# One merged load for the small tables, scale tables and first gathers ahead of the value product, and the residual product behind the fourth gate/up product

## The chip, the cores and the metric

The kernel runs on all 8 cores of one Trainium2 chip. Each core computes one batch element of 128 tokens; the cores exchange nothing. The metric is the device time of the slowest core in microseconds (us). An execution also has a span, from a core's first instruction to its last, which is a little shorter than its time.

## The reference

Per batch element, with x and ctx of 128 x 512 in float32:

```
x   = x + tanh(g0) * attention(key=ctx, value=ctx, query=layernorm(x))    # softmax over 128 x 128 scores
ln2 = layernorm(x)
Wg, Wu (512 x 1376), Wd (1376 x 512) = scales[g_idx] * (w4 - (z4[g_idx] + 1))   # 4-bit weights, 8 in an int32
out = x + tanh(g1) * ((silu(ln2 @ Wg) * (ln2 @ Wu)) @ Wd)
```

## The kernel before

Every engine runs a list of instructions that is written out by hand, in order, with semaphores between the engines. There is no scheduler: the order of the lines is the order on the engine, and an engine whose next instruction waits does nothing else.

**Loads.** SyncE issues eight loads in a row: ctx, x, `consts` (55 KB: row numbers, group counts, the two gates), `ints` (77 KB: group indices, shifts, masks, packed zeros), the scales (124 KB, into part 0 of `scale_parts`), then the packed gate/up words of three column chunks (`words`; chunk 0 is 352 columns wide, 352 KB; chunks 1 and 2 are 512 wide) and the down words.

**Attention.** TensorE (PE) turns x and the centred ctx (`ctx_c`); ScalarE (ACT) copies them out of PSUM; PE multiplies them into `score_ps`. VectorE (DVE) takes the negated maximum (L505) and scales it into the exp bias (L508); ACT takes the exp (L606); DVE normalises `probs` (L512, L515). Then PE adds ctx_c times probs to the product of `x_c` and the identity, already in PSUM: that is the transposed new x (`x2T`), copied out half by ACT (L612), half by DVE (L519). The same residual not transposed comes from one more product, probs times ctx (L797, the residual or value product); DVE adds x to it (`x2`, L524) and takes the second layernorm's statistics. Mean and variance are applied later, so the gate/up products need only `x2T`.

**Scales by gathers.** A weight's scale depends on its group index. GpSimd (POOL) writes three bf16 parts of the scales into `to_turn` (L291 to L295), PE turns that into tables (`turn_tables`, L756), ACT copies each to SBUF (`copy_table`, L566). DVE makes one-hot rows of the indices (`hot_gu` L383, `hot_down` L391); PE turns these too (L782, L812) and ACT copies them (`pick_gu` L608). A gather (`gather(n)`, L662, L658) is one product of a one-hot with a table; its result is the scale of every element of one weight tile, in one of four PSUM banks (`RING` = 4). DVE unpacks the words (L408) and forms a weight tile as (byte - 8) * gathered scale (`weight(n)`, L430). Of chunk 2 and four down tiles ACT copies the gathered scales and POOL multiplies (`form_late`). Gather n waits until the tile of gather n - 4 was formed.

**Products.** `project(j)` (L680) is one of 24 gate/up products, in the order chunk, k-tile, gate or up; the first eight are those of chunk 0. A bf16 table of zero points (POOL, L306 to L326, turned in `turn_zero_table`) is multiplied by token sums: `sum_tokens` multiplies `hot_sum` (POOL, L301) by x2T, DVE splits the sums into parts (`sum_split`, L467 and L470), and product 9 may not start before the first split has been made. After that come the gating, the turned hidden rows, the down products (L729) and the store in two halves.

## Time and profile before

| | |
|---|---|
| median of 3 runs | 61.19 us (61.03 to 61.19) |
| the profiled execution: time, span of its slowest core | 61.08 us, 59.5 us |
| spans of the 8 cores | 58.5 to 59.5 us |
| PE busy | 53.5 us (90%) |
| DVE / POOL / ACT busy | 34.6 / 27.3 / 23.7 us |
| bytes moved by DMA | 3.56 MB |

The page is of core 7, the slowest. A busy share is over the whole span, and this kernel has stretches with different limits: loads and statistics until about 8.6 us, the softmax until 12.4 us, weights and products after that. The chain of what ended last tells them apart better than the shares.

### The profile page before, as it was taken

The numbers are of one execution on the slowest core, as the hardware profiler recorded it, in microseconds if no ns is written. First come the engines' busy times: TensorE is split into PE (matmuls) and PEld (weight loads), VectorE is DVE, ScalarE is ACT, GpSimd is POOL, SyncE is SP. The second block draws the span as 40 slices with busy tenths as digits, with TensorE's granted clock in tenths as the row PEclk, the third lists the DMA queues.
The fourth block names the chain that finished last, engine by engine and source line by source line (L and its number), as shares of the span: only waits on it lengthen the run. The fifth ranks groups of instructions, "written<-read, shape, count | busy, mean of one in ns | idle before, by whom it ended". The sixth has DMA issues, their size and how long they took to land.

```text
span 59.5 us, 1044 instructions; the slowest of 8 cores (58.5 to 59.5 us)
## 1 busy us (share of the span) xinstructions
PE 53.5 (90%) x263; PEld 31.6 (53%) x263; DVE 34.6 (58%) x67; ACT 23.7 (40%) x45; POOL 27.3 (46%) x55
## 2 busy tenths in 40 slices
PE   0999949789999999989999999999999999999910
PEld 0668828674466663132432252452776889776500
DVE  1008952799999995994597979796047000060330
ACT  1800461672032896949599993002250004000000
POOL 2990160598791569795939999940000000000000
PEclk9999999999999999999999999999999999999996
DMA  0597899894000000000000000000000000000022
GB/s 0 139 262 142 236 294 286 278 344 198 6 11 0 0 6 0 0 0 6 0 0 0 0 0 0 11 0 0 0 0 0 0 0 0 0 0 0 0 88 88
DMA packets 1589, 3.56 MB, mean 60 GB/s; under 512 B 304, under 2 KB 816, under 8 KB 1456
## 3 DMA queue, kind: packets, MB, share of 16 engines
q1 hardware_dynamic: 1440, 3.38, 20.2%
q10 hardware_dynamic: 144, 0.13, 0.6%
q8 instruction: 2, 0.03, 0.2%
q14 instruction: 3, 0.02, 0.2%
HBM read 3.24 MB, written 0.26 MB: 59 GB/s over the span
## 4 chain that ended last, share of the span: by engine, by line
PE 83%; DVE 6%; issue 3%; ACT 1%; DVEq 0%; ACTq 0%
PE psum L680 31%; PE psum L729 18%; PE psum L702 8%; PE psum L718 5%; PE psum L662 4%; PE psum L709 2%; PE psum L775 2%; PE psum L792 2%; PE psum L797 2%; DVE sum_left L470 2%; PE psum L658 2%; PE psum L696 2%; PE psum L687 1%; PE psum L764 1%; DVE probs L515 1%
## 5 line engine op out<-in xcount | busy, mean ns | idle before, releaser
L680 PE MATMUL psum<-w_gu,x2T 128*128 128x512 f32 (+1 forms) x48 | 21.6, 569 | 0.0
L680 PEld LDWEIGHTS psum<-w_gu,x2T 128*128 128x128 f32 x48 | 8.1, 189 | 6.7 <-issue 5.8
L729 PE MATMUL psum<-w_down,hiddenT 128*128 128x256 f32 x44 | 11.0, 391 | 0.0
L346 POOL TENSOR_TENSOR w_gu<-late_words,w_gu 128x512 f32<-128x512 bf16 x8 | 9.2, 1173 | 2.3 <-ACT late_words L581 2.3
L430 DVE SCALAR_TENSOR_TENSOR w_gu<-words,psum 128x352 f32<-128x352 uint8 (+1 forms) x16 | 8.8, 595 | 2.3 <-PE psum L662 2.3
L729 PEld LDWEIGHTS psum<-w_down,hiddenT 128*128 128x128 f32 x44 | 7.9, 189 | 1.6 <-issue 0.5
L702 PE MATMUL psum<-warm 128*128 128x256 bf16 x22 | 5.1, 415 | 1.6 <-DVE warm L486 1.6
L594 ACT ACTIVATE hiddenT<-psum 128x512 f32<-128x512 f32 (+1 forms) x3 | 1.7, 563 | 11.8 <-PE psum L709 11.8
L571 ACT ACTIVATE w_gu<-psum 128x512 f32<-128x512 f32 x8 | 4.3, 597 | 2.1 <-PE psum L662 2.1
L581 ACT ACTIVATE late_words<-words 128x512 bf16<-128x512 uint8 x8 | 4.6, 638 | 0.0
L346 POOL TENSOR_TENSOR w_down<-late_words,w_down 128x512 f32<-128x512 bf16 x4 | 4.5, 1164 | 0.1
L702 PEld LDWEIGHTS psum<-warm 128*128 128x128 bf16 x22 | 3.1, 143 | 2.8 <-issue 1.6
L430 DVE SCALAR_TENSOR_TENSOR w_down<-down_words,psum 128x512 f32<-128x512 uint8 x7 | 4.3, 678 | 0.4 <-PE psum L658 0.4
L478 DVE COPY down_sum_left<-psum 60x128 f32<-60x128 f32 x1 | 0.3, 284 | 6.3 <-PE psum L718 6.3
L441 DVE SCALAR_TENSOR_TENSOR gated<-tanh_g,psum 128x512 f32<-128x512 f32 (+1 forms) x3 | 1.9, 627 | 2.9 <-ACT tanh_g L589 2.9
L662 PE MATMUL psum<-table,pick_gu 32*128 32x512 bf16 (+1 forms) x24 | 3.2, 359 | 0.2 <-DVE w_gu L430 0.2
L566 ACT ACTIVATE table<-psum 128x512 bf16<-128x512 bf16 x3 | 1.7, 597 | 3.6 <-PE psum L756 3.6
L718 PE MATMUL psum<-hiddenT,hot_down_sum 128*60 128x128 f32 x22 | 3.0, 279 | 0.0
L718 PEld LDWEIGHTS psum<-hiddenT,hot_down_sum 128*60 128x60 f32 x22 | 2.3, 132 | 0.8 <-issue 0.8
L662 PEld LDWEIGHTS psum<-table,pick_gu 32*128 32x128 bf16 x24 | 0.9, 91 | 3.4 <-issue 3.0
L459 DVE SCALAR_TENSOR_TENSOR hidden<-gated,small,psum 128x512 f32<-128x512 f32 x2 | 2.3, 1141 | 0.6 <-DVE gated L441 0.6
L408 DVE TENSOR_SCALAR down_words<-down_words,ints 128x512 int32<-128x512 int32 (+1 forms) x3 | 2.6, 904 | 0.0
(103 smaller groups left out, 68.2 us busy)
## 6 DMA issues: line engine op xcount, KB each, us to landing
words<-words_in SPq DMA_DIRECT2D x2, 512.0 KB, 7.5
down_words<-down_in SPq DMA_DIRECT2D x1, 1024.0 KB, 10.6
words<-words_in SPq DMA_DIRECT2D x1, 352.0 KB, 5.1
ctx_order<-ctx_order_in SPq DMA_DIRECT2D x1, 256.0 KB, 3.4
x_order<-x_order_in SPq DMA_DIRECT2D x1, 256.0 KB, 3.3
out<-y SPq DMA_DIRECT2D x1, 128.0 KB, 1.7
out<-y ACTq DMA_DIRECT2D x1, 128.0 KB, 1.8
scale_parts<-scales_in SPq DMA_DIRECT2D x1, 124.0 KB, 4.4
```

What stands on the lines that cost most here:

```text
L346: pool.tensor_tensor(tile, late_words[:, n, :], tile, ALU.mult).then_inc(late_formed, 1)
L408: dve.tensor_scalar(tile, tile, ints[:, shift:shift + 1], ints[:, I_NIBBLES:I_NIBBLES + 1], ALU.logical_shift_right, ALU.bitwise_and).then ...
L430: dve.scalar_tensor_tensor(out=tile, in0=source.bitcast(U8).rearrange("p (n t) -> p n t", t=4)[:, :, byte], scalar=-CENTRE, in1=scale, op0 ...
L441: dve.scalar_tensor_tensor(out=gated[:, c % 2, 0:WIDTH[c]], in0=tanh_g[:, c % 2, 0:WIDTH[c]], scalar=1.0, in1=psum[:, acc_bank(c, 0), 0:WI ...
L459: dve.scalar_tensor_tensor(out=hidden[:, FIRST_DOWN[c]:FIRST_DOWN[c] + KT, :].rearrange("p t (h r) -> p t h r", h=2), in0=gate.rearrange(o ...
L571: act.activation(to, gather_bank(gather_of(c, gu, t)), ACT.Copy).then_inc(scales_copied, 1)
L581: act.activation(late_words[:, late_of(c, gu, t), :], source.bitcast(U8).rearrange("p (n t) -> p n t", t=4)[:, :, byte], ACT.Copy, bias=-C ...
L662: pe.matmul(gather_bank(n)[:, 0:WIDTH[c]], pick_gu[rows, t, :], table[rows, slot, 0:WIDTH[c]], start=True, stop=True, tile_position=(rows. ...
L680: pe.matmul(psum[:, acc_bank(c, gu), 0:WIDTH[c]], x2T[:, t, :], w_gu[c][:, gu, t, :], start=(t == 0), stop=False)
L702: pe.matmul(psum[:, 4, 0:2 * P], warm[:, 0:P], warm[:, :], start=True, stop=True)
L718: mm = pe.matmul(down_sums_ps, hot_down_sum[:, i, :], hiddenT[:, i, :], start=(i == 0), stop=(i == DT - 1))
L729: mm = pe.matmul(down_ps[half], hiddenT[:, i, :], w_down[:, i, half * HALF:(half + 1) * HALF], start=(i == 0), stop=(i == DT - 1))
```

## The change

1. `consts`, `ints` and the scales are columns of one DRAM array and one SBUF tile (`tables`, 128 x 512 int32), loaded by one DMA of 256 KB in place of three. Everything that waited for one of the three loads now waits for this one. The bytes are the same.
2. Order on DVE: the first step on the group indices stands ahead of the statistics of x; both scale splits (L402), the unpacking of the zeros and of the words of chunk 0 stand ahead of the scores' maximum; the one-hots for down stand between the exp bias and the reciprocal; weights 0 and 1 stand ahead of the copy of x2T, and all eight of chunk 0 ahead of the addition of x.
3. Order on PE: the one-hots are turned ahead of the scores; tables 1 and 0 right behind the scores; gathers 0 to 3 ahead of the wait for `probs`; the down one-hots and table 2 between the x2T product and product 0; the residual product behind gate/up product 3, the second ring of gathers behind product 2 where it stood behind 1. The PSUM of table 0 is moved from bank 6 to bank 3.
4. Order on ACT: the copies of the turned one-hots and of table 1 stand ahead of the exp.
5. POOL: the zero-point work starts at a new wait, for `probs_made`; the two copies into `hot_sum`, which stood ahead of it, stand behind it.

```diff
@@ loads (SyncE)
-            sp.dma_start(consts[:, :], consts_in).then_inc(consts_loaded, 16)
-            sp.dma_start(ints[:, :], ints_in).then_inc(ints_loaded, 16)
-            sp.dma_start(scale_parts[:, 0, :], scales_in).then_inc(scales_loaded, 16)
+            sp.dma_start(tables[:, 0:C_COLS + I_COLS + S_COLS], tables_in).then_inc(tables_loaded, 16)
@@ POOL
-            pool.wait_ge(hot_made, 1)
-            for copy in range(2):
-                pool.tensor_copy(hot_sum[:, :, copy * 2 * ROWS:(copy + 1) * 2 * ROWS],
-                                 hot_gu[:, :, :, :].rearrange("p t m r -> p t (m r)")).then_inc(hot_sum_made, 1)
-
-
+            pool.wait_ge(probs_made, 1)
             pool.wait_ge(z_unpacked, 1)
...
+            pool.wait_ge(hot_made, 1)
+            for copy in range(2):
+                pool.tensor_copy(hot_sum[:, :, copy * 2 * ROWS:(copy + 1) * 2 * ROWS],
+                                 hot_gu[:, :, :, :].rearrange("p t m r -> p t (m r)")).then_inc(hot_sum_made, 1)
@@ ACT
-            act.wait_ge(bias_made, 1)
-            act.activation(probs[:, :], score_ps, ACT.Exp, bias=exp_bias, scale=score_scale, accum_out=exp_sum).then_inc(exp_made, 1)
             act.wait_ge(hot_turned, 1)
             act.activation(pick_gu[:, :, :], pick_gu_ps.rearrange("p (t k) -> p t k", t=KT), ACT.Copy).then_inc(pick_copied, 1)
             copy_table(1)
+            act.wait_ge(bias_made, 1)
+            act.activation(probs[:, :], score_ps, ACT.Exp, bias=exp_bias, scale=score_scale, accum_out=exp_sum).then_inc(exp_made, 1)
             copy_table(0)
@@ PE
-            for n in range(4):
-                gather(n)
-            pe.matmul(x2_ps, probs[:, :], ctx_order[:, :], start=True, stop=True).then_inc(valued, 1)
+            pe.wait_ge(hot_down_made, 1)
+            pe.wait_ge(exp_made, 1)
+            for c in range(3):
+                pe.transpose(pick_down_ps[:, c * P:(c + 1) * P], hot_down[:, KT * c:KT * c + KT, :].rearrange("p t r -> p (t r)"), ident_b[:, :])
+            turn_tables((2,))
             pe.wait_ge(x2T_copied, 2)
 
             for j in range(GU_JOBS):
                 project(j)
-                if j in (1, 4, 7, 9, 11, 13, 16, 19):
+                if j == 3:
+                    pe.wait_ge(table_copied[0], 1)
+                    pe.matmul(x2_ps, probs[:, :], ctx_order[:, :], start=True, stop=True).then_inc(valued, 1)
+                if j in (2, 4, 7, 9, 11, 13, 16, 19):
```

On PE, from the turning of ctx to the second ring of gathers, before (names as in the code; a count of 8 transposes of `to_turn` is two tables):

```order
L769 MATMUL psum<-ident,ctx_c 128x128 x4
L775 MATMUL psum<-ctxT,xT 128x128 x4
L782 MATMUL psum<-ident_b,hot_gu 64x128 x8
L787 MATMUL psum<-ident,x_c 128x128 x4
L756 MATMUL psum<-ident_b,to_turn 128x128 x8
L792 MATMUL psum<-probs,ctx_c 128x128 x4
L662 MATMUL psum<-table,pick_gu 128x352 x4
L797 MATMUL psum<-ctx_order,probs 128x512
L680 MATMUL psum<-w_gu,x2T 128x352 x2
L662 MATMUL psum<-table,pick_gu 128x352 x4
L812 MATMUL psum<-ident_b,hot_down 128x128 x3
L756 MATMUL psum<-ident_b,to_turn 128x128 x4
```

The same stretch on PE in the changed kernel:

```order
L775 MATMUL psum<-ident_b,hot_gu 64x128 x8
L782 MATMUL psum<-ctxT,xT 128x128 x4
L755 MATMUL psum<-ident_b,to_turn 128x128 x8
L788 MATMUL psum<-ident,x_c 128x128 x4
L661 MATMUL psum<-table,pick_gu 128x352 x4
L794 MATMUL psum<-probs,ctx_c 128x128 x4
L800 MATMUL psum<-ident_b,hot_down 128x128 x3
L755 MATMUL psum<-ident_b,to_turn 128x128 x4
L679 MATMUL psum<-w_gu,x2T 128x352 x3
L661 MATMUL psum<-table,pick_gu 128x352 x4
L679 MATMUL psum<-w_gu,x2T 128x352
L808 MATMUL psum<-ctx_order,probs 128x512
```

Four gathers and two tables now stand ahead of the product that waits for `probs`, seven transposes behind it, and the residual product has gone from ahead of the first gate/up product to behind the fourth.

On DVE, from the maximum of the scores to the statistics of x2, before (`z` is the tile of unpacked zeros, `x` with 128x8x64 is x2):

```order
L505 TENSOR_REDUCE small<-psum 128x1
L508 TENSOR_TENSOR small<-small 128x1
L402 TENSOR_TENSOR scale_parts<-scale_parts 128x248
L435 TENSOR_SCALAR z<-ints 128x128
L512 RECIPROCAL small<-small 128x1
L515 TENSOR_SCALAR probs<-probs,small,tanhs 128x128
L408 TENSOR_SCALAR words<-words,ints 128x704
L391 TENSOR_TENSOR hot_down<-index,consts 128x384
L519 COPY x2T<-psum 128x256
L430 SCALAR_TENSOR_TENSOR w_gu<-words,psum 128x352 x4
L524 TENSOR_TENSOR x<-psum,x_order 128x8x64
L430 SCALAR_TENSOR_TENSOR w_gu<-words,psum 128x352 x4
```

On DVE in the changed kernel, from the one-hots on:

```order
L399 TENSOR_TENSOR tables<-tables 128x248 x2
L432 TENSOR_SCALAR z<-tables 128x128
L405 TENSOR_SCALAR words<-words,tables 128x704
L505 TENSOR_REDUCE small<-psum 128x1
L508 TENSOR_TENSOR small<-small 128x1
L388 TENSOR_TENSOR hot_down<-index,tables 128x384
L511 RECIPROCAL small<-small 128x1
L514 TENSOR_SCALAR probs<-probs,small,tanhs 128x128
L427 SCALAR_TENSOR_TENSOR w_gu<-words,psum 128x352 x2
L518 COPY x2T<-psum 128x256
L427 SCALAR_TENSOR_TENSOR w_gu<-words,psum 128x352 x6
L525 TENSOR_TENSOR x<-psum,x_order 128x8x64
```

The maximum now stands behind the unpacking of the words of chunk 0, and x2 behind all eight weights of chunk 0.

## Rows read from the trace of the kernel before

**Rows 1.** The page: its first line.

```profile
span 59.5 us, 1044 instructions; the slowest of 8 cores (58.5 to 59.5 us)
```

**Rows 2.** The chain that ended last, core 7: start us, us, what.

```profile
9.90 0.30 DVE small L505
...
10.61 0.07 ACT probs L606
...
11.61 0.75 DVE probs L515
...
12.49 1.13 PE psum L792 x8
...
14.02 1.06 PE psum L797 x2
15.08 1.18 PE psum L680 x4
...
16.67 0.27 PE psum L812 x3
16.94 0.22 PE psum L756 x4
...
22.63 0.43 PE psum L662 x4
...
24.70 0.61 DVE w_gu L430
...
25.44 0.66 PE psum L662 x3
```

**Rows 3.** The x2T product on the fastest core, core 6, in its timeline.

```profile
11.54 1.13 PE L792 MATMUL psum<-probs,ctx_c 128*128 128x128 f32 x8 [0.23 <-DVE probs L515]
```

**Rows 4.** Timeline of core 7 around the softmax: start us, us, engine, line, operation, [idle before].

```profile
1.96 0.42 SPq L254 DMA_DIRECT2D consts<-consts_in  x1
...
6.02 0.69 DVE L493 BATCH_NORM_STATS2 stats<-x_order 128x6 f32<-128x512 f32 x1
...
7.49 0.42 DVE L383 TENSOR_TENSOR hot_gu<-index,consts 128x256 bf16<-128x256 f32 x1
...
8.66 1.13 PE L775 MATMUL psum<-ctxT,xT 128*128 128x128 f32 x8 [0.84 <-ACT ctxT L600]
...
9.72 0.41 PE L782 MATMUL psum<-ident_b,hot_gu 128*64 128x128 bf16 x8
...
10.80 0.34 DVE L435 TENSOR_SCALAR z<-ints 128x128 int32<-128x128 int32 x1
...
11.59 0.67 PE L756 MATMUL psum<-ident_b,to_turn 128*128 128x128 bf16 x8 [0.37 <-POOL to_turn L291]
11.61 0.74 DVE L515 TENSOR_SCALAR probs<-probs,small,tanhs 128x128 f32<-128x128 f32 x1 [0.18 <-DVE small L512]
11.68 0.59 POOL L295 COPY to_turn<-scale_parts 128x480 bf16<-128x480 bf16 x1
...
12.07 1.09 ACT L566 ACTIVATE table<-psum 128x512 bf16<-128x512 bf16 x2 [0.42 <-PE psum L756]
12.27 0.72 DVE L408 TENSOR_SCALAR words<-words,ints 128x704 int32<-128x704 int32 x1
```

**Rows 5.** DMA issues of core 7: KB each, us from issue to landing.

```profile
consts<-consts_in SPq DMA_DIRECT2D x1, 55.0 KB, 3.9
```

**Rows 6.** DMA issues of core 0, same columns.

```profile
words<-words_in SPq DMA_DIRECT2D x1, 352.0 KB, 6.8
```

**Rows 7.** Timeline of core 7: DVE behind the softmax.

```profile
15.79 1.08 DVE L524 TENSOR_TENSOR x<-psum,x_order 128x512 f32<-128x512 f32 x1
...
16.71 1.80 DVE L430 SCALAR_TENSOR_TENSOR w_gu<-words,psum 128x352 f32<-128x352 uint8 x4
...
20.77 1.28 DVE L430 SCALAR_TENSOR_TENSOR w_gu<-words,psum 128x512 f32<-128x512 uint8 x2
...
23.06 0.69 DVE L430 SCALAR_TENSOR_TENSOR w_gu<-words,psum 128x512 f32<-128x512 uint8 x1 [0.81 <-PE psum L662]
```

More of the change, by code:

```diff
@@ L178, in build_program @@
         pick_gu_ps = psum[:, 7].bitcast(BF16)[:, 0:KT * P]
-        table_ps = [psum[:, bank].bitcast(BF16)[:, 0:D] for bank in (6, 5, 2)]
+        table_ps = [psum[:, bank].bitcast(BF16)[:, 0:D] for bank in (3, 5, 2)]
         pick_down_ps = psum[:, 2].bitcast(BF16)[:, D:D + 3 * P]
@@ L397, in scale_part @@
                 if n == 1:
-                    dve.wait_ge(scales_loaded, 16)
+                    dve.wait_ge(tables_loaded, 16)
                 else:
@@ L492, in _ @@
             dve.wait_ge(x_order_loaded, 16)
+            group_step(0)
             dve.bn_stats(stats[:, 1, :], x_order[:, :]).then_inc(stats_made, 1)
-            group_step(0)
+            group_step(1)
             dve.wait_ge(stats_made, 2)
             dve.bn_aggr(moments[:, 1, :], stats[:, 1, :]).then_inc(moments_made, 1)
-            group_step(1)
+            group_step(2)
             dve.wait_ge(moments_made, 2)
             dve.tensor_scalar(neg_mean, moments[:, 1, 0:1], -1.0, None, ALU.mult).then_inc(neg_mean_made, 1)
-            group_step(2)
             one_hots()
             scale_part(1)
+            scale_part(2)
+            unpack_zeros()
+            unpack(flat(words[0]), words_loaded[0])
             dve.wait_ge(scored, 1)
@@ L515, in _ @@
             dve.tensor_scalar(probs[:, :], probs[:, :], exp_inv, tanhs[:, 0:1], ALU.mult, ALU.mult).then_inc(probs_made, 1)
-            unpack(flat(words[0]), words_loaded[0])
-            down_one_hots()
+            for n in range(2):
+                weight(n)
             dve.wait_ge(x2T_made, 1)
             dve.tensor_copy(x2T[:, 2:4, :], x2T_ps[1].rearrange("p (t m) -> p t m", t=2)).then_inc(x2T_copied, 1)
-            for n in range(4):
+            for n in range(2, 4):
+                weight(n)
+            for n in range(4, 8):
                 weight(n)
@@ L525, in _ @@
                               x_order[:, :].rearrange("p (t h r) -> p t h r", t=KT, h=2), ALU.add).then_inc(x2_made, 1)
-            for n in range(4, 8):
-                weight(n)
             dve.wait_ge(x2_made, 1)
@@ L644, in gather @@
                     pe.wait_ge(table_copied[1], 1)
[L645 removed]
+                if n == 2 * KT:
                     pe.wait_ge(table_copied[0], 1)
@@ L770, in _ @@
             mm.then_inc(ctx_turned, 1)
-            pe.wait_ge(xT_copied, 1)
-            pe.wait_ge(ctxT_copied, 1)
-            for t in range(KT):
-                mm = pe.matmul(score_ps, xT[:, t, :], ctxT[:, t, :], start=(t == 0), stop=(t == KT - 1))
-            mm.then_inc(scored, 1)
             pe.wait_ge(ident_b_made, 1)
@@ L784, in _ @@
             mm.then_inc(hot_turned, 1)
+            pe.wait_ge(xT_copied, 1)
+            pe.wait_ge(ctxT_copied, 1)
+            for t in range(KT):
+                mm = pe.matmul(score_ps, xT[:, t, :], ctxT[:, t, :], start=(t == 0), stop=(t == KT - 1))
+            mm.then_inc(scored, 1)
+            turn_tables((1, 0))
             pe.wait_ge(x_centred, 1)
@@ L788, in _ @@
                           skip_group_check=True)
-            turn_tables((1, 0))
+            for n in range(4):
+                gather(n)
             pe.wait_ge(probs_made, 1)
@@ L794, in _ @@
             mm.then_inc(x2T_made, 1)
-            for n in range(4):
-                gather(n)
-            pe.matmul(x2_ps, probs[:, :], ctx_order[:, :], start=True, stop=True).then_inc(valued, 1)
+            pe.wait_ge(hot_down_made, 1)
[3 more added lines that the diff above has]
+            turn_tables((2,))
             pe.wait_ge(x2T_copied, 2)
@@ L801, in _ @@
                 project(j)
-                if j in (1, 4, 7, 9, 11, 13, 16, 19):
+                if j == 3:
+                    pe.wait_ge(table_copied[0], 1)
+                    pe.matmul(x2_ps, probs[:, :], ctx_order[:, :], start=True, stop=True).then_inc(valued, 1)
+                if j in (2, 4, 7, 9, 11, 13, 16, 19):
                     if j == 4:
                         turn_zero_table()
-                    first = {1: 4, 4: 8, 7: 12, 9: 16, 11: 20, 13: 24, 16: 28, 19: 32}[j]
+                    first = {2: 4, 4: 8, 7: 12, 9: 16, 11: 20, 13: 24, 16: 28, 19: 32}[j]
                     for n in range(first, min(first + RING, len(picked))):
                         gather(n)
-                if j == 1:
-                    pe.wait_ge(hot_down_made, 1)
-                    pe.wait_ge(exp_made, 1)
-                    for c in range(3):
-                        pe.transpose(pick_down_ps[:, c * P:(c + 1) * P], hot_down[:, KT * c:KT * c + KT, :].rearrange("p t r -> p (t r)"), ident_b[:, :])
-                    turn_tables((2,))
                 if j == 5:
@@ L919 @@
         down[:, 2 + c] = np.concatenate([dq[c * P // 2:(c + 1) * P // 2]] * 2)
-    shared = {"consts_in": consts, "scales_in": np.ascontiguousarray(scale_cols), "ints_in": ints, "down_in": down}
+    shared = {"tables_in": np.concatenate([consts.view(np.int32), ints, scale_cols.view(np.int32)], axis=1), "down_in": down}
     for c, (lo, hi) in enumerate(CHUNKS):
```

25 lines of the change are left out of this document (11 added, 14 removed).

## The prediction

> **What bounds the kernel now.** I read the chain of what ended last first. From 12.49 us to the last product it is nearly all PE, and what starts that run is the end of `probs` on DVE: maximum 9.90, exp 10.61, `probs` 11.61 to 12.36 [rows 2]. So there are two regions: the road to `probs`, where PE has little to do, and the run behind it, where every PE instruction counts unless PE has to wait. The spans agree. Core 6 starts the x2T product at 11.54 and has a span of 58.5, core 7 starts it at 12.49 and has 59.5 [rows 1 to 3]: 46.96 and 47.01 us remain on both. An earlier `probs` on the slowest core is worth its full amount, if the run keeps its length. All times below are of core 7; P is the end of `probs`, 12.36.
>
> The run has one place where PE is not the limit. At 22.63 PE starts the fourth ring of gathers; then the chain goes through DVE (weight 11 at 24.70) and returns to PE at 25.44 for gather 17 [rows 2], which needs the tile of gather 13, weight 11. Ahead of that DVE had stood idle 0.81 us for a gather of PE [rows 7]. Both engines are close to the limit there, and what reaches the end is the later of the two.
>
> **The road to `probs`, part by part.**
>
> *One-hots turned ahead of the scores: 0.* PE stood idle 0.84 us before the scores at 8.66, waiting for the copy of ctx, and turning the one-hots takes 0.41 [rows 4]. DVE makes them by 7.91 (7.49 + 0.42); they fit if they are made by about 8.1. If this cover were gone the scores would slip one to one.
>
> *The merged load: 0, if it lands by about 6.2.* DVE is free for the first index step at 6.02 [rows 4], and the statistics of x now stand behind it. From there to the made one-hots it is 1.89 us, the same instructions in another order. So a landing up to 0.2 later than 6.02 is hidden, and each later bit moves the scores. `consts` stood in the same place of the queue and landed at 1.96 + 3.9 = 5.86 [rows 4, 5]; that is the lower bound, for 55 KB. Upper bound: the slowest nearby row, 352 KB in 6.8 us on core 0 [rows 6], scaled to 256 KB is 4.9, a landing at 6.9 and a cost of 0.7. I take 6.1, near `consts`, since it is the same place in the queue.
>
> *Words of chunk 0 ahead of the maximum: 0, on a narrow margin.* Behind the one-hots (7.91) stand two scale splits, the zeros and this unpacking of 0.72 us [rows 4]. At 0.4, 0.4 and 0.34 for the first three it ends near 9.8, just ahead of 9.90. But now it also waits for its load. Its issue moves up by two places, to about 1.96 + 0.46 = 2.42. On core 0 it took 6.8 us from issue to landing: 9.2 if nothing else gets faster, and the maximum could then start at 9.2 + 0.1 + 0.72, about 10.0. It had the same bytes ahead of it, so I expect no later. Cost 0 on core 7, up to 0.1 elsewhere.
>
> *Table 1 ahead of the exp: +0.15.* PE can turn table 1 where the one-hots started before, 9.72. From the start of such a turn to the start of the copy it was 0.48 (11.59 to 12.07), and one copy of the pair takes 0.55 [rows 4]. The exp can start at 10.75 in place of 10.61. The bounds are 0, if the exp waits for its bias anyway, and 0.6, if POOL's writes into `to_turn` come late.
>
> *`probs` itself: -0.40.* `probs` is 128x128, two per-partition scalars, 0.74 us. The zeros are the same shape and kind of instruction, 0.34 us, with POOL idle. During `probs` POOL was copying 0.59 us into `to_turn` (11.68 to 12.27), and `probs` ended just behind it [rows 4]. In the changed kernel those copies are over by about 10.1, because the second scale split is made before the maximum, and POOL then waits for `probs`. I take the zeros' time: -0.40. Bounds 0 and -0.40.
>
> The Trainium skill (SBUF — State Buffer, Who interferes with whom) says that DVE and GpSimd share a port pair as an exclusive lock: whichever starts first keeps it for its whole instruction, and `tensor_scalar` can need it. The trace agrees as far as it goes, 0.74 against 0.34. By this rule -0.40 stands, but the same rule speaks against the early split and unpacking, which now fall on POOL's copies; that is the second rival below.
>
> *Sum for the slowest core:* +0.15 - 0.40 = -0.25 on core 7. Eight cores now depend on two more landings each, and the slowest need not be the same one; I add 0.1 for that. P moves by **-0.15**.
>
> **The run behind `probs`**, as offsets from P. Before: product 0 at +2.72 (15.08), fourth ring at +10.27 (22.63).
>
> *PE.* The x2T product ends at +1.26. The down one-hots and table 2 (0.27 + 0.22) fill the time in which x2T is copied; the copy took 0.42 on DVE, so product 0 can start near +1.93. That is 0.79 earlier: the first gathers and the residual product (1.06) [rows 2] are no longer ahead of it. Between product 0 and the fourth ring there were 7.55 us; the residual product comes in (+1.06) and the down pieces go out (-0.49), 8.12: fourth ring at 1.93 + 8.12 = +10.05, 0.22 earlier.
>
> *DVE.* Before, x2 started at 15.79 and weight 8 at 20.77 [rows 7]: 4.98 us, of which weights 4 to 7 are four times 0.43 (four of them in 1.80 us, each begun a little before the last ends), 1.72. Now those are made before x2, so 3.26 remain. But x2 starts later: the residual product ends at 1.93 + 4 x 0.59 (half of the 1.18 for two products) + 0.43 (a ring of gathers) + 1.06 = +5.78, x2 starts at +5.90 and weight 8 at +9.16, against +8.41. DVE is 0.75 later there, nearly what its idle time of 0.81 can take. So weight 11 comes at about +12.3 where it came at +12.34 (24.70), and gather 17 at +13.0 where it was +13.08 (25.44) [rows 2]. I take **-0.1**. Bounds: -0.5, if DVE does not hold PE up at all (0.22 and the 0.25 for which PE waited), and +0.3, if the port or a gather costs DVE that much more.
>
> *POOL.* The zeros took 4.71 us, from 13.33 to 18.04. Without `hot_sum` ahead of them they start at P + 0.1 and are placed near +4.8; PE wants them behind product 4, near +6.3. `hot_sum` is two copies, about 1.0 us, done near +5.9, and the sums start at +8. Behind the new wait stand only these, and both are over a microsecond early: 0.
>
> *Behind gather 17* the order is the same on every engine.
>
> **Sum:** -0.15 - 0.1 = **-0.25 us** against the profiled execution's 61.08, so 60.83. The median is 0.11 above that execution: 60.94. I say **60.9**. What a measurement here can tell from no change is about 0.3%, 0.18 us.
>
> **Rivals.**
>
> *The gain is returned on POOL's port: 61.15 (0.17).* The second split, the zeros and the words meet POOL's four copies. If the words wait for the 0.59 us copy, the slack of about 0.1 is gone and the maximum is 0.4 late; or table 1 is late and the exp behind it. Then P does not move. For it: DVE's margin. Against it: POOL's copies start once the split is over and only the last is long.
>
> *A load is waited for: 61.7 (0.23).* One mechanism: the words of chunk 0 stand ahead of the maximum, so their landing is on the softmax's road. It decides from a landing of about 9.1 on. If merging speeds nothing and the landing stays where it was on core 0, 10.16 (issue three places behind `consts`, 3.36, and 6.8), the maximum starts at 11.0, and P moves by 1.1 - 0.25. With half of that, the landing at 9.65, it is +0.5. For it: core 0's row; the merged load's own lateness (up to 0.7) adds to the same end. Against: issue two places earlier, and fewer, larger transfers ahead.
>
> *DVE does not bind: 60.5 (0.20).* If DVE has more room than I count, PE keeps its 0.22 and loses its wait of 0.25, and P gives 0.25.
>
> **Chances.** My forecast 0.40 (its own range 60.7 to 61.1), the others as above. Faster: 0.32 of mine and the 0.20, so 0.52. Same: the rest of mine, 0.08, 0.15 of the port's, 0.02 of the load's: 0.25. Slower: 0.23. Range 60.4 to 61.7: from the last rival and a little below it to the middle of the load rival; the bounds of +0.7 and +1.1 are what is left out.
>
> **What would show it.** `probs` near 0.34 us; the exp near 10.75, directly behind a table copy; the words of chunk 0 ending before the scores; product 0 at P + 1.9; a new idle time of DVE of about 1.2 us before weight 4; no wait of DVE for gather 12; PE waiting about 0.5 us for weight 9; gather 17 at P + 13.0; 47 us or a little less behind the start of the x2T product. I am wrong if the first index step waits for the merged load beyond 6.3, if DVE waits for the words, or if `probs` still takes 0.74.

## The result: 64.13 us, slower by 4.2%, and the profile after

The changed kernel took 64.13 us in the median (63.29 to 64.39), against 61.19 before; the ratio is 1.042 [1.038, 1.046]. The forecast was 60.9, in a range that ended at 61.7. The profiled execution took 64.25. In some executions the cores of one die, or a single core, run slower for a while and the time is longer by over 1.5%: the ratios here and below leave those out, the medians and ranges are over all.

The first lines of the page of the changed kernel, which answer [rows 1], and its line of clock slices:

```profile
span 62.7 us, 1044 instructions; the slowest of 8 cores (60.3 to 62.7 us)
PE 53.6 (85%) x263; PEld 31.9 (51%) x263; DVE 33.9 (54%) x67; ACT 24.0 (38%) x45; POOL 27.5 (44%) x55
PEclk9999999657999999999999999999999999999999
```

PE is as busy as before (53.6 and 53.5 us). What is new is idle time, and a dip of the clock. The spans by core, in the view of the cores:

```profile
core 0: 60.6 us, clock 1.000
core 1: 62.7 us, clock 0.973
...
core 7: 62.6 us, clock 0.973
```

The other cores lie between 60.3 and 60.8; even the fastest is behind the slowest of before, 59.5. The chain that ended last, on core 1, answers [rows 2]:

```profile
1.95 6.23 DMA tables<-tables_in
...
11.30 0.64 POOL to_turn L288 x2
12.07 1.01 PE psum L755 x8
```

It begins with the merged load, which is 10% of the span. The road on core 1 in the timeline, for [rows 4] (idle time and what ended it in brackets):

```profile
8.34 0.18 DVE L367 SCALAR_TENSOR_TENSOR index<-tables 128x20 f32<-128x20 int32 x1 [2.44 <-DMA tables<-tables_in]
8.44 0.69 DVE L491 BATCH_NORM_STATS2 stats<-x_order 128x6 f32<-128x512 f32 x1
...
9.62 0.42 DVE L380 TENSOR_TENSOR hot_gu<-index,tables 128x256 bf16<-128x256 f32 x1
...
10.19 0.41 PE L775 MATMUL psum<-ident_b,hot_gu 128*64 128x128 bf16 x8 [3.52 <-DVE hot_gu L380]
...
10.54 1.16 PE L782 MATMUL psum<-ctxT,xT 128*128 128x128 f32 x8
...
11.07 0.64 DVE L405 TENSOR_SCALAR words<-words,tables 128x704 int32<-128x704 int32 x1
...
11.80 0.29 DVE L505 TENSOR_REDUCE small<-psum 128x1 f32<-128x128 f32 x1
...
12.88 2.02 PE L788 MATMUL psum<-ident,x_c 128*128 128x128 f32 x8
...
15.29 1.16 PE L794 MATMUL psum<-probs,ctx_c 128*128 128x128 f32 x8
```

DVE stands idle for 2.44 us until the merged load has landed. The statistics of x stand behind that wait though x has long been there, and PE stands idle for 3.52 us, then turns the one-hots, and only then reaches the scores: 10.54 where it was 8.66 [rows 4]. The Trainium skill (DMA: Bandwidth & Descriptors, Why a DMA increments its semaphore by 16 and not by 1) says that only the full count means that all data has landed; the trace agrees, since the index step, which needs only the first half of the columns, starts 0.16 us behind the end of the whole transfer (1.95 + 6.23).

The merged load on core 0 (KB, us from issue to landing), for [rows 5]:

```profile
tables<-tables_in SPq DMA_DIRECT2D x1, 256.0 KB, 4.9
```

Over the eight cores the merged load landed at 6.5, 6.7, 6.9, three times 7.0, 7.8 and 8.2 us. Before, the 55 KB of `consts` landed at 4.9 to 5.9 in the same place of the queue, `ints` at 6.1 to 6.9 and the scales at 7.3 to 8.2. (The kernel before issues nine loads, not eight; the argument does not depend on it.)

On core 0, at full clock all through, the softmax and what follows can be read beside core 7 before:

```profile
9.23 1.16 PE L782 MATMUL psum<-ctxT,xT 128*128 128x128 f32 x8
...
10.49 0.29 DVE L505 TENSOR_REDUCE small<-psum 128x1 f32<-128x128 f32 x1
...
10.77 0.67 PE L755 MATMUL psum<-ident_b,to_turn 128*128 128x128 bf16 x8 [0.38 <-POOL to_turn L288]
10.86 0.58 POOL L292 COPY to_turn<-tables 128x480 bf16<-128x480 bf16 x1
10.96 0.50 DVE L508 TENSOR_TENSOR small<-small 128x1 f32<-128x1 f32 x1 [0.17 <-DVE small L505]
...
11.24 0.60 ACT L565 ACTIVATE table<-psum 128x512 bf16<-128x512 bf16 x1 [1.25 <-PE psum L755]
...
11.74 0.45 ACT L608 ACTIVATE probs<-psum,small 128x128 f32<-128x128 f32 x1
...
12.72 0.35 DVE L514 TENSOR_SCALAR probs<-probs,small,tanhs 128x128 f32<-128x128 f32 x1 [0.18 <-DVE small L511]
...
13.22 1.13 PE L794 MATMUL psum<-probs,ctx_c 128*128 128x128 f32 x8 [0.43 <-DVE probs L514]
```

From the scores to the x2T product it is 3.99 us; it was 3.83 (8.66 to 12.49 [rows 2, 4]). `probs` is 0.39 shorter, but from the maximum to the exp it is 1.25 in place of 0.71.

PE and DVE behind that, core 0, for [rows 7]:

```profile
15.13 2.01 PE L679 MATMUL psum<-w_gu,x2T 128*128 128x352 f32 x6 [0.39 <-DVE x2T L518]
17.07 0.47 PE L661 MATMUL psum<-table,pick_gu 32*128 32x352 bf16 x4
...
23.67 0.37 PE L661 MATMUL psum<-table,pick_gu 32*128 32x512 bf16 x1 [0.24 <-DVE w_gu L427]
...
26.74 0.39 PE L661 MATMUL psum<-table,pick_gu 32*128 32x512 bf16 x4
```

```profile
17.50 1.81 DVE L427 SCALAR_TENSOR_TENSOR w_gu<-words,psum 128x352 f32<-128x352 uint8 x4 [1.76 <-PE psum L661]
19.30 1.09 DVE L525 TENSOR_TENSOR x<-psum,x_order 128x512 f32<-128x512 f32 x1
20.49 0.69 DVE L357 BATCH_NORM_STATS2 stats<-x 128x6 f32<-128x512 f32 x1
...
22.84 1.28 DVE L427 SCALAR_TENSOR_TENSOR w_gu<-words,psum 128x512 f32<-128x512 uint8 x2
```

From the start of the x2T product to the end it is 47.4 us on every core (47.37 to 47.50) where it was 47.0 to 47.2.

**The difference of the two slowest cores is made of four parts**, core 1 after against core 7 before, 62.7 - 59.5 = 3.2 us: the scores start 1.88 later (10.54 and 8.66); from there to the x2T product it is 0.16 longer even on a core at full clock; on core 1 it is 0.76 more than that (4.75 against 3.99), with the clock down; and the run behind is 0.40 longer. The six other cores lack the clock part, and their load came earlier, hence their 60.3 to 60.8.

The clock on core 1, in windows of one microsecond (columns: us, then busy share and count of PE, PEld, DVE, ACT and POOL, granted clock, DMA share, GB/s):

```profile
11.00:12.00 1.00, 0.70 (x7) 0.50 (x5) 0.90 (x3) 0.30 (x1) 0.94 (x4) 0.79 0.90 262
12.00:13.00 1.00, 0.93 (x9) 0.96 (x10) 0.83 (x3) 0.25 (x1) 0.74 (x2) 0.50 1.06 352
...
15.00:16.00 1.00, 1.00 (x10) 0.71 (x7) 0.69 (x2) 0.00 (x0) 0.71 (x4) 1.00 0.00 0
```

PE had been idle for 3.52 us before 10.19. The granted clock falls in the slice from 11 and is at 0.50 (1.2 of 2.4 GHz) from 12 to 15, on the turning of the tables, the product of x_c and the first gathers. Core 7, idle for 3.15 us, does the same. With the clock down, the x2T product waits for PE's own work and not for `probs`, which ended at 14.58: the product of x_c took 2.02 us where it took 1.11 on core 0, and the four gathers that the change put ahead of the x2T product are 0.46 us more on the chain. The four executions of the changed kernel each have a core at a mean clock of 0.964 to 0.973, the one at 64.02 on the same two cores as here. In 52 executions of the kernel before, taken beside the experiments, no core is below 0.990.

### The profile page after: what moved, and what is told of

Its sections match the earlier page's. It is cut to its first block, busy times and chain, and to the rows that moved or that the text cites. A ratio compares the mean times of both kernels' runs of the same rounds, so it can differ in the third digit from the quotient of the medians.

```text
span 62.7 us, 1044 instructions; the slowest of 8 cores (60.3 to 62.7 us)
## 1 busy us (share of the span) xinstructions
PE 53.6 (85%) x263; PEld 31.9 (51%) x263; DVE 33.9 (54%) x67; ACT 24.0 (38%) x45; POOL 27.5 (44%) x55
## 4 chain that ended last, share of the span: by engine, by line
PE 64%; DVE 11%; DMA 10%; issue 6%; SPq 1%; POOL 1%; DVEq 0%; POOLq 0%
PE psum L679 28%; PE psum L728 17%; DMA tables<-tables_in 10%; PE psum L717 5%; DVE w_gu L427 4%; PE psum L661 3%; PE psum L788 3%; PE psum L708 2%; PE psum L794 2%; DVE x L525 2%; PE psum L755 2%; PE psum L657 2%; PE psum L695 1%; DVE tables L399 1%; DVE stats L357 1%
## 5 line engine op out<-in xcount | busy, mean ns | idle before, releaser
L701 PE MATMUL psum<-warm 128*128 128x256 bf16 x22 | 4.2, 370 | 1.6 <-DVE warm L483 1.6
L616 ACT ACTIVATE zero_table<-psum 128x1024 bf16<-128x1024 bf16 x1 | 1.0, 1024 | 4.5 <-PE psum L745 4.5
```

The costliest lines, as they stand in the source:

```text
L701: pe.matmul(psum[:, 4, 0:2 * P], warm[:, 0:P], warm[:, :], start=True, stop=True)
```

## The experiments

**Theory.** DVE's first index step moved ahead of the statistics of x, so the landing of the loads that it waits for now sets the start of the scores. The merged load makes that landing later, long idle time of PE brings the clock down on top, and the residual product's new place holds up DVE behind the softmax. **Rivals:** the merged transfer costs by itself; the late scores are PE's order alone; the clock is the cause, and the lateness would be hidden without it.

The first two change one thing each; the others say what they change.

**Merge undone.** Three loads into slices of the same tile, three semaphores; the new orders stay.

```diff
-sp.dma_start(tables[:, 0:C_COLS + I_COLS + S_COLS], tables_in).then_inc(tables_loaded, 16)
+sp.dma_start(tables[:, 0:C_COLS], ...).then_inc(consts_loaded, 16)
+sp.dma_start(tables[:, C_COLS:C_COLS + I_COLS], ...).then_inc(ints_loaded, 16)
+sp.dma_start(tables[:, C_COLS + I_COLS:...], ...).then_inc(scales_loaded, 16)
```

> The changed kernel with the merged load cut back into three, in the order constants, indices, scales; every order of instructions stays changed. Theory A (the merged load lands with its last byte, and the softmax's road now waits for it): the first index step goes back to 6.5 to 7.0 us on every core, PE's idle time ahead of the one-hots falls under 1.5 us, no core shows a halved clock, and the time is 61.6 to 62.2 (still above 61.19, because the first scale split, which waits for a load that landed at up to 8.2, now stands ahead of the maximum). Rival B (the new orders cost the time whatever the loads do): 63.3 or more. Rival C (fewer and larger transfers help the words behind them): the words land later by 0.5 us or more than in the changed kernel and DVE waits for them.

63.55 us, ratio 1.024 [1.017, 1.030], where 61.6 to 62.2 us was expected. Better than the change (1.042), by less than expected. The index step starts at 6.17 to 7.90 us: it needs `ints`, the second of the three, which is itself later than 6.02. Two of the cores also waited for the words of chunk 0 (0.33 and 0.55), and two had a fallen clock. So the merge is part of the loss, and the early index step loses without it.

**Merge alone**, put into the kernel before with its orders as they were.

```diff
-sp.dma_start(consts[:, :], consts_in) ... ints ... scales
+sp.dma_start(tables[:, 0:C_COLS + I_COLS + S_COLS], tables_in).then_inc(tables_loaded, 16)
```

> The kernel before with only the three small loads merged, all orders as before. Theory A: the load lands at 6.5 to 8.2 here too, but only the index steps and the variance of x stand behind it; scores do not wait, PE idles no longer than 1.5 us, the clock stays full, and the time is 61.2 to 61.8. Rival D (the merged load is bad by itself, by whatever waits for it): 63 or more. Rival C (merging helps): 60.9 or less.

61.27 against 61.06 on the same chip, ratio 1.003 [1.001, 1.006], in 10 runs. Core 5 of its profile, DVE, with the statistics of x first:

```profile
5.50 0.69 DVE L489 BATCH_NORM_STATS2 stats<-x_order 128x6 f32<-128x512 f32 x1
7.46 0.18 DVE L366 SCALAR_TENSOR_TENSOR index<-tables 128x20 f32<-128x20 int32 x1 [1.28 <-DMA tables<-tables_in]
...
9.81 0.29 DVE L501 TENSOR_REDUCE small<-psum 128x1 f32<-128x128 f32 x1 [0.75 <-PE psum L771]
```

Here too DVE waits, 1.28 us, and on this core, the slowest, it costs nothing, since DVE still waits for PE 0.75 us before the maximum. On core 6, where it waits 1.66 us, the cover is gone: from the scores to the x2T product it is 4.60 us in place of 3.83. But its scores were early (7.44) and its span is 59.1. The rival that the merged transfer costs much by itself is out: it costs 0.3% here, and by what stands behind its wait.

**Scores freed.** The change with the statistics of x ahead of the index steps, and the scores ahead of the turned one-hots.

```diff
-group_step(0); bn_stats; group_step(1); bn_aggr; group_step(2); neg_mean
+bn_stats; bn_aggr; neg_mean; group_step(0); group_step(1); group_step(2)
 # on PE
-transpose hot_gu x8; scores x4
+scores x4; transpose hot_gu x8
```

> The changed kernel (one merged load, residual product moved) with the statistics of x back ahead of the index steps and the one-hots turned behind the scores, so that nothing ahead of the scores waits for the merged load. Theory A: the scores run at 7.5 to 8.7 us again, but the maximum still stands on DVE behind everything that needs the load and starts 2.5 to 3.0 us behind the first index step, so P is hardly earlier; time 62.8 to 63.6. Rival J (the two orders ahead of the scores are most of the loss): time under 62.2. For the clock: PE now works in two shorter pieces with two waits; if a core still falls to half clock, one long wait is not what it takes.

63.65 us, ratio 1.040 [1.035, 1.045]: not told apart from the change, and just above the 62.8 to 63.6 expected. Core 1:

```profile
8.13 0.18 DVE L367 SCALAR_TENSOR_TENSOR index<-tables 128x20 f32<-128x20 int32 x1 [1.32 <-DMA tables<-tables_in]
...
8.19 1.13 PE L774 MATMUL psum<-ctxT,xT 128*128 128x128 f32 x8 [0.84 <-ACT ctxT L598]
...
10.98 0.29 DVE L504 TENSOR_REDUCE small<-psum 128x1 f32<-128x128 f32 x1
```

The scores start at 8.19 and are ready at 9.32, and the maximum starts at 10.98. DVE has 2.85 us of work in order between the index step and the maximum (index steps, one-hots, two splits, zeros, words). So the late load reaches the maximum by two roads, over PE's order and over DVE's. On core 1 of the change they end within 0.01 of each other (scores 10.54 + 1.16, words 11.07 + 0.64), and freeing one gives little. From the index step to the end it is 52.9 to 53.0 us on cores 0 to 3, where it is 53.5 to 53.6 in the change; but the step now stands behind the statistics, and where its load came early it starts later for it (7.24 to 7.56 on cores 0, 2 and 6, without a wait). PE now waits behind the scores instead, and in each of the five executions a core's clock falls (0.972 or 0.973).

**PE kept busy.** 12 further products of the zero tile that PE warms up on, ahead of the one-hots; the result of nothing depends on them.

```diff
 mm.then_inc(ctx_turned, 1)
+keep_busy(12)
```

> The changed kernel with 12 more products of the zero tile behind the turned ctx, about 1.3 us of PE work into its idle time; nothing useful is added. Theory A's second half (on the slowest cores PE stands idle over 3 us, then runs 3 us at half clock, which costs about 1.3 us): no core shows a mean clock under 0.99 and the time falls to 62.6 to 63.0. Rival E (the clock falls for another reason): clocks of 0.97 stay and so does 64.1. Rival F (the added work delays the one-hots on all cores): the time rises above 64.3.

63.93 us, ratio 1.047 [1.039, 1.055]; 62.6 to 63.0 us was expected. Too short: core 5 was still idle for 1.85 us before the one-hots, and its clock fell (0.973, span 62.1). The other cores, at 0.993 or more, had 60.3 to 61.2.

**The same with 26 products.**

```diff
+keep_busy(26)
```

> The changed kernel with 26 added products of the zero tile behind the turned ctx, about 2.8 us, so that PE works through nearly its whole wait for the one-hots; nothing useful is added. 12 of them did not help: a core that still stood idle 1.85 us fell to half clock. Theory A's second half: with idle stretches under 1 us no core falls to half clock and the slowest core loses only the late load, time 62.6 to 63.2. Rival E (the fall has another cause): clocks of 0.97 remain, time 63.6 or more.

63.78 us, ratio 1.045 [1.039, 1.050]; 62.6 to 63.2 us was expected. The slowest core in the view of the cores, and PE on it:

```profile
core 7: 62.2 us, clock 1.000
```

```profile
7.75 2.24 PE L701 MATMUL psum<-warm 128*128 128x256 bf16 x19
10.48 0.41 PE L776 MATMUL psum<-ident_b,hot_gu 128*64 128x128 bf16 x8 [0.49 <-DVE hot_gu L380]
```

No core is below 0.996 in the profile, nor below 0.990 in any of the four executions, and the kernel is as slow as the change. So filling PE's idle time keeps the clock up, and that does not give the time back. Part of that is the experiment's own: on cores 0, 1, 2, 5 and 6 the filler runs past the moment at which the one-hots are made. On cores 3, 4 and 7 it does not; there the index step starts at 8.20, 8.41 and 8.63, and the spans are 61.7, 61.9 and 62.2, that is, the index step plus 53.5. In the change's own profile cores 0, 2 and 3 give the same: 7.03, 7.20 and 7.15, with 60.6, 60.8 and 60.7. With a fallen clock it is 54.4 (8.34 and 62.7) and 54.5 (8.06 and 62.6). The rival "the clock is the cause" is out as the whole cause: without it the load's lateness is still paid in full, and the clock adds 0.8 to 1.0 us where it falls.

Next, the run behind the softmax.

**Residual product back** ahead of the first gate/up product, the second ring behind product 1, x2 between weights 3 and 4; the rest as changed.

```diff
+pe.matmul(x2_ps, probs, ctx_order).then_inc(valued, 1)      # ahead of the wait for x2T
-if j == 3: pe.matmul(x2_ps, probs, ctx_order) ...
-if j in (2, 4, 7, ...):
+if j in (1, 4, 7, ...):
```

> The changed kernel with the residual product back ahead of gate/up product 0, the addition of x back ahead of weights 4 to 7 and the second ring behind product 1; loads and the road to probs stay changed. Theory G (the move makes DVE late at weight 8, and what follows the start of the x2T product grows from 47.0 to 47.4): that length falls back to 47.0 and the time by 0.3 to 0.4, to 63.7 to 63.8. Rival H (the length grew for another reason, the gathers or the copy of x2T): the length stays at 47.4 and the time at 64.1. Rival I (the move is a gain as such): 64.4 or more.

62.95 us, ratio 1.028 [1.022, 1.033]: more than forecast. From the x2T product to the end it is 46.5 to 46.7 in place of 47.4. So the product's new place costs 0.7 to 0.9, and the rest of the new order there (gathers 0 to 3 made early, the down one-hots and table 2 in the gap of the x2T copy) gains 0.4 to 0.5 on the 47.0 before.

**Residual move alone**, in the kernel before.

```diff
-pe.matmul(x2_ps, probs, ctx_order).then_inc(valued, 1)      # ahead of the wait for x2T
+if j == 3: pe.matmul(x2_ps, probs, ctx_order).then_inc(valued, 1)
-if j in (1, 4, 7, ...):
+if j in (2, 4, 7, ...):
+# weights 4 to 7 ahead of x2; down one-hots and table 2 behind the second ring as before, so behind product 2
```

> The kernel before with only the residual product moved behind gate/up product 3 (second ring behind product 2, addition of x behind weights 4 to 7); loads and the road to probs as before. Theory G (the move alone makes DVE late and PE waits for it): what follows the start of the x2T product grows from 47.0 to 47.6 or more, time 61.6 to 62.1. Rival H (the move costs only together with the moved gathers): the length stays within 0.1 of 47.0 and the time at 61.1.

62.16 against 61.18, ratio 1.017 [1.015, 1.019]. DVE on core 0:

```profile
17.10 1.81 DVE L430 SCALAR_TENSOR_TENSOR w_gu<-words,psum 128x352 f32<-128x352 uint8 x4 [1.22 <-PE psum L660]
19.26 1.08 DVE L524 TENSOR_TENSOR x<-psum,x_order 128x512 f32<-128x512 f32 x1 [0.34 <-PE psum L800]
...
22.79 1.28 DVE L430 SCALAR_TENSOR_TENSOR w_gu<-words,psum 128x512 f32<-128x512 uint8 x2
```

DVE is idle for 1.22 us before weight 4 and for 0.34 before x2; weight 8 comes 10.29 us behind the start of the x2T product, where it came 8.28 behind (12.49 to 20.77 [rows 2, 7]), and 48.0 us follow in place of 47.0. By itself the move costs 1.0.

**Both of the named losses taken back**: three loads, and the residual product back.

> The changed kernel with two parts undone together: three loads again, and the residual product ahead of product 0. What is left is the orders on the road to probs, the earlier gathers and down tables, and POOL's wait. If the parts add up as measured one by one (residual about -1.0, merged load about -0.6), the time is 61.9 to 62.6. Rival: the loads and the residual product were all of it: 60.8 to 61.2.

63.04 us, ratio 1.015 [1.009, 1.021]. The ratio rests on two executions, at 61.78 and 62.14 us, and with them the parts add up as expected (61.9 to 62.6); the two others, at 63.93 and 63.98, have clocks down to 0.945. In the profile, of the one at 63.93, the run behind is 46.5 to 46.7. The front is not mended: the index step starts at 6.00 to 8.02, two cores wait 0.67 and 0.93 for the words of chunk 0, and five of the eight cores ran at full clock or nearly in the profile (the others at 0.945 to 0.972). Early order, late loads.

**The front as before**: three loads, residual product back, statistics first, scores ahead of the one-hots, words of chunk 0 between bias and reciprocal, zeros and down one-hots behind `probs`. Kept are both early splits, POOL's wait, table 1 ahead of the exp and the early gathers.

```diff
 scale_part(1); scale_part(2)
-unpack_zeros(); unpack(words[0])
 neg_max; exp_bias
-down_one_hots()
+unpack(words[0])
 reciprocal; probs
+unpack_zeros(); down_one_hots()
```

> What seems worth keeping: three loads, statistics and scores as before, residual product ahead of product 0; kept of the change: gathers 0 to 3 and both tables ahead of the wait for probs, the down one-hots and table 2 behind the x2T product, one weight ahead of the copy of x2T, the second scale split ahead of the maximum, POOL waiting for probs; the words of chunk 0 are unpacked between bias and reciprocal. Theory A with G: the scores run as early as before, the length behind the x2T product is 46.5 as with the residual product back, no halved clock, and the time is 60.3 to 60.8. Rival: the gathers wait for table 1 behind the exp and hold the x2T product up by 0.3 or more, or the bias waits for POOL's copies: 61.0 or more.

61.04 us, ratio 0.999 [0.997, 1.001], where 60.3 to 60.8 us was expected. So the whole loss lies in what this kernel took back: the merged load, the orders on the way to the maximum (they were taken back together, not one by one), and the residual move. The ratios put a size on each, from the change by way of two kernels above: residual product back, 1.042 to 1.028; three loads on top, to 1.015; the orders on top, to 0.999. That is 0.9, 0.8 and 1.0 us, each within some 0.5. What it keeps is worth nothing in the sum: 46.6 behind the x2T product (0.4 gained), but the exp 1.40 to 1.77 us behind the maximum on cores 0 to 2 (0.71 before), since ACT copies table 1 first.

**The exp ahead of the copy of table 1**, in that kernel.

```diff
-copy_table(1)
 act.activation(probs, score_ps, ACT.Exp, ...)
+copy_table(1)
```

> The kernel with the front as before (e8) and one order changed: on ACT the exp stands ahead of the copy of table 1, behind that of the one-hots only. In e8 the exp started 1.4 to 1.8 us behind the maximum where it was 0.72. Theory: that order cost 0.5 to 1.0 us on the road to the x2T product; undone, the exp starts 0.8 to 0.9 behind the maximum. The gathers then wait for table 1 up to 0.3 us past probs, the length behind the x2T product stays 46.5, and the time is 60.5 to 60.8. Rival (the bias is late on POOL's port, not the exp on ACT): the exp stays 1.2 or more behind the maximum and the time at 61.0.

60.97 us, ratio 0.997 [0.994, 1.000]; 60.5 to 60.8 us was expected. The exp is 0.76 to 0.84 behind the maximum, but now gathers 0 to 3 stand on PE ahead of the x2T product and wait for the late table: on core 0 the product starts 1.00 behind the start of `probs`, where it is 0.49 in the kernel above. The gain goes from one wait to the next.

**Table 2 written late** by POOL, behind the wait for `probs`, in the change.

```diff
-pool.tensor_copy(to_turn[:, 2, ...], ...).then_inc(down_scales_placed, 1)
 pool.wait_ge(probs_made, 1)
+pool.tensor_copy(to_turn[:, 2, ...], ...).then_inc(down_scales_placed, 1)
```

> The changed kernel with POOL's largest copy into table 2 put behind the wait for probs; nothing else. If DVE's bias, a one-element operation with two inputs in SBUF that took 0.50 us, waited for that copy, it takes 0.16 now and the down one-hots behind it stay at 0.55; the exp then starts right behind the copy of table 1 or the bias, 0.1 to 0.3 earlier. Rival (it waited for one of the smaller copies or for something else): 0.4 to 0.5 stays. The time moves by no more than 0.3 either way, 63.8 to 64.2.

64.73 us (63.70 to 65.07, too scattered for a ratio), where 63.8 to 64.2 was expected; the time says nothing on this edit, the trace does. The bias on core 0, beside ACT's copy of table 1:

```profile
12.58 0.60 ACT L563 ACTIVATE table<-psum 128x512 bf16<-128x512 bf16 x1 [1.72 <-PE psum L753]
12.63 0.16 DVE L506 TENSOR_TENSOR small<-small 128x1 f32<-128x1 f32 x1 [0.17 <-DVE small L503]
```

The bias, one element per partition, takes 0.16 where it took 0.50 beside POOL's 0.58 us copy, and yet the exp is 1.16 to 1.25 behind the maximum on cores 2, 3 and 6, where the maximum itself waited 0.38 at most: ACT's copy of table 1 binds, not the bias. The Trainium skill (SBUF — State Buffer, Who interferes with whom) says that a DVE instruction with two SBUF inputs contends with a GpSimd instruction that reads SBUF; the trace agrees, 0.50 and 0.16.

**Split early**, the part of the change whose forecast gain came, put into the kernel before.

```diff
 scale_part(1)
+scale_part(2)
 neg_max; exp_bias
-scale_part(2)
 # POOL
-pool.wait_ge(hot_made, 1); hot_sum x2
+pool.wait_ge(probs_made, 1)
 ... zero points ...
+pool.wait_ge(hot_made, 1); hot_sum x2
```

> The kernel before with one thing of the changed one: the second scale split ahead of the maximum, and POOL's zero-point work behind a wait for probs, so that POOL is idle while DVE makes probs. My step of the prediction (POOL's copies cost probs 0.40 us): probs takes 0.35 in place of 0.74, the x2T product starts 0.3 to 0.4 earlier and the time is 60.7 to 60.8. Rival K (the same wait for the port moves to the exp bias, a two-input operation at 0.16 us, which took 0.50 in the changed kernel): probs is 0.35 but the bias takes up to 0.5, and the time stays at 61.0 to 61.1.

60.79 against 61.18, ratio 0.996 [0.993, 0.999], in 10 runs: the lowest median of all versions, 0.4% under the kernel before. On core 0:

```profile
9.96 0.59 POOL L295 COPY to_turn<-scale_parts 128x480 bf16<-128x480 bf16 x1
...
10.74 0.46 ACT L607 ACTIVATE probs<-psum,small 128x128 f32<-128x128 f32 x1 [1.40 <-DVE small L510]
...
11.73 0.35 DVE L516 TENSOR_SCALAR probs<-probs,small,tanhs 128x128 f32<-128x128 f32 x1 [0.18 <-DVE small L513]
```

POOL's long copy is over by 10.55, `probs` takes 0.35, and from the scores to the x2T product it is 3.44 us in place of 3.83: the full 0.39. `probs` takes 0.34 or 0.35 on every core, but only cores 0, 1 and 6 keep the gain or nearly (3.43 to 3.47). On cores 2 and 3 the bias, beside POOL's copy, takes 0.29 and 0.40 in place of 0.16. On cores 5 and 7, where the index step waited over 1 us for its load, the maximum waits for DVE's own work, the second split in it, and the road is 4.06 and 4.28. So the ratio gives 0.2 us and not 0.4.

**The last three ask whether the merged load pays if it comes second in the queue.** First: the change with this load issued ahead of x, and its first index step ahead of the wait for x.

```diff
-sp.dma_start(x_order[:, :], x_order_in).then_inc(x_order_loaded, 16)
 sp.dma_start(tables[:, ...], tables_in).then_inc(tables_loaded, 16)
+sp.dma_start(x_order[:, :], x_order_in).then_inc(x_order_loaded, 16)
```

> The changed kernel with one order changed on SyncE: the merged load is issued ahead of x, second in the queue (on DVE the wait for x stands behind the first index step). In all profiles so far a second load of 256 KB landed at 4.4 to 6.1 us, the merged one in third place at 5.9 to 8.5. Theory A: the first index step starts near 6.0 on nearly all cores; x now lands at 6 to 8 in its place, so its turning, the scores and its statistics wait for it instead. If the scores follow x's landing by about 1.5 us, they start at 8 to 9.5, the time is 62.0 to 63.2. If instead the place in the queue does not matter to the tables (rival), the first index step stays at 6.7 to 8.4.

64.42 us, ratio 1.055 [1.047, 1.062]: worse, and far from the forecast. DMA issues of core 0:

```profile
tables<-tables_in SPq DMA_DIRECT2D x1, 256.0 KB, 3.3
x_order<-x_order_in SPq DMA_DIRECT2D x1, 256.0 KB, 6.0
```

The merged load lands at 4.4 to 5.6 and the index step starts at 5.3 to 6.6, as hoped. But now x lands at 6.9 to 8.0 (it was 4.4 to 5.9), and the scores start at 9.7 to 11.5. Two transfers of 256 KB have changed places, and with them the lateness. Besides, 1.5 us from x to the scores was expected; it was 2.3 on core 5 and up to 3.7 where PE was slower. The turning of ctx on core 5 and on core 1, where x was turned at 7.33 and 7.38:

```profile
8.23 0.60 PE L768 MATMUL psum<-ident,ctx_c 128*128 128x128 f32 x4
```

```profile
9.11 1.06 PE L768 MATMUL psum<-ident,ctx_c 128*128 128x128 f32 x4
```

On core 1 the same products take 1.06 us, and the scores start 1.34 later than on core 5. PE had been idle for 1.78 us there and for 1.73 on core 5. The profile's clock column reads 1.00 on core 1 (0.50 on core 0, where the turning took 1.06 too), so what slows core 1 stays open.

**The same with the residual product back**, and **with the exp ahead of table 1 too**:

> The same, and the residual product back ahead of product 0. It should stand 0.8 to 1.0 us under e13, as in the two comparisons so far (64.1 to 63.0, and 61.2 to 62.2 for the move alone): 61.2 to 62.3. If it stands under 61.0, the place of the load was all that kept the rest of the change from being a gain.

> The same as e14, and the exp ahead of the copy of table 1 on ACT. With the exp 0.8 behind the maximum in place of 1.25, and no wait of the gathers, 0.2 to 0.4 under e14: 60.9 to 62.0. Rival: the maximum is late anyway behind the words of chunk 0, and the exp's order moves nothing.

63.61 us, ratio 1.042 [1.034, 1.050], and 63.93 (63.02 to 64.58, too scattered for a ratio). The first is 0.81 under the 64.42 above, as expected of the residual product. Both came out well above their forecasts, and for the same reason: the scores start at 9.3 to 10.8 and at 9.3 to 11.6; behind the x2T product both have 46.5 to 46.8.

## Why the prediction was wrong, step by step

- **"The merged load: 0 ... I take 6.1, near `consts`."** This is the step that failed most. It landed at 6.5 to 8.2. I took the place in the queue for what sets a landing; what the rows bear out is the bytes up to and with its own, so its nearest row was the scales' load (7.3 to 8.2), not `consts`. The mechanism stood there ("each later bit moves the scores"), and so did the sign of being wrong, a wait beyond 6.3: the index step waited on every core, until 6.72 to 8.34. My upper bound was too low as well: scaling 352 KB gave 4.9 us from issue to landing, and it took 4.6 to 6.2. Measured: +1.88 at the scores in place of 0.
- **"One-hots turned ahead of the scores: 0."** The condition was right, made by about 8.1 or one to one. They were made at 10.04 on core 1.
- **The clock** stood in no step. Idle time of PE that I had let the load fill could bring it down; it cost 0.76 on core 1, 0.46 of it through the early gathers, which then stood ahead of the x2T product.
- **"Words of chunk 0 ... 0"** held in the change: no wait on any core (with three loads some cores waited, 0.33 to 0.93). The load rival named the wrong load; its mechanism, a landing put on the softmax's road by a new order, is what happened, to the merged one. Its 61.7 was also summed too high: with a landing at 9.65 the maximum starts at 10.47, 0.57 later, and less the 0.25 that is +0.3, not +0.5.
- **"Table 1 ahead of the exp: +0.15."** +0.54 on core 0 (1.25 against 0.71): close to the bound of 0.6, by its own condition. PE waited 0.38 for POOL's writes, began table 1 at 10.77, 0.38 behind the scores' end, and the copy came 0.47 behind that.
- **"`probs` itself: -0.40."** -0.39, in the change and alone. But the lock did not go away: it fell on the bias (0.50 for 0.16), hidden there only because table 1 was later still. The port rival was right in part: the road from the scores to x2T is 0.16 longer, not 0.25 shorter.
- **"Product 0 near +1.93", "+5.90" for x2, "+9.16" for weight 8.** With P at 13.07 on core 0 they came at +2.06, +6.23 and +9.77. x2 waited last not for the residual product, which I had costed (it ended at 19.19), but for weights 4 to 7 (19.31): their gathers start behind product 2, three products took 1.94 where I counted 0.59 each, and DVE was idle for 1.76 where I said 1.2. And x2 to the statistics of x2 is now 1.19 us, a dependency that weights 4 to 7 had covered (they began 0.92 behind x2 [rows 7]). Measured: **+0.4 in place of -0.1**; ring 16 to 19 starts at P + 13.67.
- **"DVE does not bind"** was wrong; it binds harder: PE waits 0.24 at 23.67 for weight 8.
- **POOL: 0** held, as the zeros were turned on PE at 19.62 without a wait.

What stays open: what decides that one core's clock falls and another's not. Core 2 of the change was idle for 2.65 us and kept it, and so did core 0 of the kernel with both losses taken back, idle for 2.95; core 5 of the kernel with 12 further products was idle for 1.85 and lost it. That the merged load is slow through the traffic of the other cores was not tried; a kernel on one core would tell.

## What to carry to other kernels

A merged load serves its first reader only when its last byte is there: cost it by the row of the last of its parts, and look at all cores, before anything is put behind its wait. When an order is moved ahead, ask of each wait in it what stood behind it before (here nothing that the scores needed) and what stands behind it now (the softmax). And of a contention that is removed, ask which instruction will next stand beside it.

## What the runs showed of the hardware

- Of three transfers of 256 KB issued in a row while eight cores load, the second landed at 4.4 to 6.1 us and the third at 5.9 to 8.5 in all profiles, whichever data they held. In the changed kernel the third scattered by 1.7 us over the cores of one execution, and the metric takes the slowest core.
- After idle time of PE of 3.15 and 3.52 us the clock was granted at 0.50 for about 3 us, in the middle of later work and not right behind the idle time; it cost 0.76 and 0.86 us on the way from the scores to the x2T product. Filling the idle time with 26 products kept every core at 0.990 or more.
- A DVE instruction of one element per partition with two inputs took 0.50 us beside a copy of POOL and 0.16 without.
